# The first six tiles of x transposed by TensorE instead of the DMA queues, with the sine tables moved behind the third tile

**Trace summary.** One profiled execution on the slowest core, in us unless ns is written; L12 is line 12 of the kernel. 1 busy time (PEld: TensorE's weight loads), 2 busy tenths in 40 slices (PEclk: granted clock), 3 DMA queues, 4 the chain that ended last, 5 costly groups with the idle time before them and its releaser, 6 DMA issues.

```text
span 3813.2 us, 55403 instructions; the slowest of 8 cores (3795.0 to 3813.2 us)
## 1 busy us (share of the span) xinstructions
PE 3371.8 (88%) x16900; PEld 1563.9 (41%) x16900; DVE 2003.0 (53%) x3087; ACT 1726.7 (45%) x2668; POOL 519.9 (14%) x293
## 2 busy tenths in 40 slices
PE   1899656778784899999999999999999999999999
PEld 0344333444442344444444444444444444444444
DVE  6578454544415766666667777777765211121211
ACT  3156254666742466776766666666653000000000
POOL 1000000000000123333332333333320000000000
PEclk8999858999997999999999999999999999999999
DMA  9569989887837666666666666666647545454451
GB/s 209 134 194 275 226 244 242 227 236 201 205 66 159 205 192 198 211 199 210 192 191 205 201 214 198 203 213 201 212 155 240 143 123 118 122 133 128 104 138 58
DMA packets 485348, 698.44 MB, mean 183 GB/s; under 512 B 265664, under 2 KB 376256, under 8 KB 463424
## 3 DMA queue, kind: packets, MB, share of 16 engines
q1 hardware_dynamic: 449328, 658.72, 58.8%
q0 software_dynamic: 35728, 36.18, 6.4%
HBM read 575.77 MB, written 94.37 MB: 176 GB/s over the span
## 4 chain that ended last, share of the span: by engine, by line
PE 43%; DVE 16%; DMA 14%; ACT 13%; issue 8%; SPq 4%; DVEq 0%; ACTq 0%; POOL 0%; POOLq 0%
PE bank L855 12%; PE quad L855 12%; DMA h<-arena 9%; DVE arena L1126 5%; PE quad L786 5%; PE bank L770 4%; ACT arena L1318 3%; ACT arena L1260 3%; PE quad L702 3%; ACT arena L1265 3%; PE bank L702 3%; PE bank L750 2%; DMA arena<-wg 2%; DVE arena L996 2%; ACT arena L1360 2%
## 5 line engine op out<-in xcount | busy, mean ns | idle before, releaser
L786 PE MATMUL quad<-arena 128*128 128x512 fp8e4 x5120 | 1154.0, 380 | 80.5 <-ACT arena L1356 62.6
L786 PEld LDWEIGHTS quad<-arena 128*128 128x128 bf16 (+1 forms) x5120 | 493.9, 98 | 713.9 <-issue 140.5
L653 POOL TENSOR_TENSOR arena<-arena 128x1024 fp8e4<-128x1024 fp8e4 x240 | 482.6, 2030 | 1067.1 <-DVE arena L996 583.6
L786 PE MATMUL bank<-arena 128*128 128x512 fp8e4 x2048 | 483.8, 379 | 1.0 <-DVE arena L1176 1.0
L1260 ACT ACTIVATE arena<-arena,wsc 128x1024 int16<-128x1024 f32 x384 | 419.9, 1140 | 79.3 <-DVE arena L996 34.1
L855 PE MATMUL quad<-arena 128*128 128x512 fp8e4 x2048 | 444.6, 379 | 0.0
L855 PE MATMUL bank<-arena 128*128 128x512 fp8e4 x2048 | 444.6, 379 | 0.0
L1230 DVE TENSOR_TENSOR arena<-arena 128x512 bf16<-128x512 bf16 x64 | 27.0, 423 | 691.9 <-ACT arena L1414 661.1
L1356 ACT ACTIVATE arena<-quad 128x512 f32<-128x512 f32 x384 | 225.5, 587 | 262.5 <-DVE bank L1201 195.2
L1360 ACT ACTIVATE arena<-quad,c_ag 128x512 bf16<-128x512 f32 x256 | 176.3, 689 | 280.9 <-PE quad L786 164.6
L786 PEld LDWEIGHTS bank<-arena 128*128 128x128 f16 x2048 | 200.2, 98 | 243.2 <-issue 2.0
(11 more groups left out here) (139 smaller groups left out, 3221.5 us busy)
## 6 DMA issues: line engine op xcount, KB each, us to landing
arena<-wd SPq DMA_DIRECT2D x256, 512.0 KB, 5.7
arena<-wg SPq DMA_DIRECT2D x64, 1024.0 KB, 7.1
arena<-wu SPq DMA_DIRECT2D x64, 1024.0 KB, 6.6
arena<-wg SPq DMA_DIRECT2D x128, 512.0 KB, 5.3
arena<-wu SPq DMA_DIRECT2D x128, 512.0 KB, 5.4
h<-arena SPq DMA_DIRECT2D x256, 128.0 KB, 5.8
arena<-h SPq DMA_DIRECT2D x16, 2048.0 KB, 8.5
arena<-woT POOLq DMA_DIRECT2D x20, 1024.0 KB, 23.8
```

Of the source, the lines that this page charges most:

```text
L653: e.tensor_tensor(wb(nb, out, 2 * j, 1024), wb(nb, a, 2 * j, 1024), wb(nb, b, 2 * j, 1024), ALU.subtract, saturate=False).then_inc(s[sem]. ...
L786: mm = e.matmul(bank(dst), xa(p, a, f), wb(nb, b, f), start=(start and f == 0), stop=(f == 7), skip_group_check=not start)
```

**Starting point.**

| | before |
|---|---|
| time, median of 3 runs | 3972.99 us (3826.17 to 4262.96) |
| time of the profiled execution | 3814.77 us |
| its span, slowest core | 3813.2 us (all cores 3795.0 to 3813.2) |
| TensorE matmul busy | 3371.8 us (88%) |
| VectorE busy | 2003.0 us (53%) |
| ScalarE busy | 1726.7 us (45%) |
| mean granted TensorE clock, slowest core | 0.958 |
| DMA packets, bytes | 485348, 698.44 MB |

**Task.**

```python
xn = layernorm(x)                                    # x: (8, 2048, 2048) f32, one [2048, 2048] slice per core
q_in = clip(round(xn * s), -128, 127) / s            # s = 127 / max|row|
xqkv = q_in @ wqkv.T                                 # 2048 -> 3072: 16 query heads, 4 key, 4 value heads of 128
xq, xk = rope(xq, xk)                                # cos and sin of position * frequency
probs = softmax(causal(xq @ xk.T / sqrt(128)))
a = quant(rmsnorm(probs @ v)) @ wo.T
h = silu(quant(xn) @ ternary(w_gate).T) * (quant(xn) @ ternary(w_up).T)     # 2048 -> 8192
g = silu(quant(rms_norm(h)) @ ternary(w_down).T)
out = x + a * g
```

**Modification.** Three things change, all in the QKV stage. Step X of tiles 0 to 5 is 16 transposes by TensorE against the identity, in two halves of eight that each fill one PSUM bank (6 and 7) as bf16, and ScalarE copies each half to where the DMA transpose wrote it. Units 0 to 35 therefore go through banks 0 to 5 only, later units through all eight. The tables are made after step X of tile 2 rather than ahead of step B of tile 1, and tiles 4 and 5 start one or more places later in the list. The loads of the first two pieces are queued behind the store of unit 29 instead of at the start. Tiles 6 to 15 are transposed by DMA as before. The diff:

```diff
--- before.py
+++ after.py
@@ -54,14 +54,23 @@
 OLOAD = {(qb, o): max(i for i, (z, n) in enumerate(OLOADS) if n == o and z <= qb) for qb in range(4) for o in range(4)}
 
 
+def unit_bank(i):
+
+    return i % 6 if i < 36 else i % 8
+
+
+
+PRIOR = {i: max([j for j in range(i) if unit_bank(j) == unit_bank(i)], default=None) for i in range(len(UNITS))}
+
+
 def qkv_schedule():
 
 
 
-    seq = [("A", 0), ("V", 0), ("B", 0), ("C", 0), ("X", 0), ("mm", 0), ("A", 1), ("V", 1), ("tab",),
+    seq = [("A", 0), ("V", 0), ("B", 0), ("C", 0), ("X", 0), ("mm", 0), ("A", 1), ("V", 1),
            ("B", 1), ("C", 1), ("X", 1), ("mm", 1), ("A", 2), ("V", 2), ("B", 2), ("C", 2), ("X", 2), ("mm", 2),
-           ("A", 3), ("V", 3), ("B", 3), ("C", 3), ("X", 3)]
-    start = {3: 4, 5: 5} | {27 + 6 * k: 6 + k for k in range(8)} | {73: 14, 77: 15}
+           ("tab",), ("A", 3), ("V", 3), ("B", 3), ("C", 3), ("X", 3)]
+    start = {4: 4, 6: 5} | {27 + 6 * k: 6 + k for k in range(8)} | {73: 14, 77: 15}
     k = 0
     for i in range(3, len(UNITS) + 3):
         if i < len(UNITS):
@@ -209,7 +218,7 @@
 
 SEMS = (
     "dve act c_ident c_neg c_norm c_freq c_tpos red sin tab vset "
-    "x_in0 x_in1 xs var rr spb xi xb xT0 xT1 xf_st wq_in0 wq_in1 wq_in2 wq_in3 wq_in4 wq_in5 mm evq evv rot kT_in0 kT_in1 kT_in2 "
+    "x_in0 x_in1 xs var rr spb xi xb xtm xev xT0 xT1 xf_st wq_in0 wq_in1 wq_in2 wq_in3 wq_in4 wq_in5 mm evq evv rot kT_in0 kT_in1 kT_in2 "
     "rq_st0 rq_st1 rq_st2 rq_st3 rq_st4 rq_st5 rq_st6 rq_st7 "
     "pc_in0 pc_in1 pc pcv qh_in0 qh_in1 qh_in2 scm ex pvm pve osq ovar orr oxi oq oT0 oT1 wo_in0 wo_in1 wom woe "
     "sa_st0 sa_st1 sa_st2 sa_st3 wsum wtm wsc "
@@ -389,6 +398,13 @@
             return (wg_d, wu_d)[r % 2][nb][:, ((r // 2) * 4 + j) * 1024:((r // 2) * 4 + j + 1) * 1024]
         return wd_d[p[1] // 2][:, (p[1] % 2) * 1024:(p[1] % 2 + 1) * 1024]
 
+    def transposed(e, s, t):
+
+        if t < 6:
+            e.wait_ge(s["xev"].h, 2 * t + 2)
+        else:
+            e.wait_ge(s[f"xT{t % 2}"].h, (t // 2 - 2) * 16)
+
 
     def sync_program(e, s):
         def load_x(t):
@@ -437,23 +453,20 @@
         e.dma_start(freq, bass.AP(freq_d.tensor, 0, [[0, 128], [1, 64]])).then_inc(s["c_freq"].h, 16)
         e.dma_start(tpos, tpos_d).then_inc(s["c_tpos"].h, 16)
         e.dma_start(neg, neg_d).then_inc(s["c_neg"].h, 16)
-        load_piece(0)
-        load_piece(1)
         for item in QKV:
             if item[0] == "B" and item[1] + 2 < NT:
                 e.wait_ge(s["xi"].h, item[1] + 1)
                 load_x(item[1] + 2)
-            elif item[0] == "X":
+            elif item[0] == "X" and item[1] >= 6:
                 t = item[1]
                 e.wait_ge(s["xb"].h, t + 1)
-                if t >= 6:
-                    e.wait_ge(s["mm"].h, max(i for i, u in enumerate(UNITS) if u[0] == t - 6) + 1)
-                    e.wait_ge(s["xf_st"].h, (t - 5) * 16)
+                e.wait_ge(s["mm"].h, max(i for i, u in enumerate(UNITS) if u[0] == t - 6) + 1)
+                e.wait_ge(s["xf_st"].h, (t - 5) * 16)
                 e.dma_start_transpose(at("xft", XF + (t % 6) * 4096, 2048, BF16).rearrange("p (f n) -> p f n", n=128),
                                       xb(t)).then_inc(s[f"xT{t % 2}"].h, 16)
             elif item[0] == "XS":
                 t = item[1]
-                e.wait_ge(s[f"xT{t % 2}"].h, (t // 2 + 1) * 16)
+                transposed(e, s, t)
                 e.dma_start(xf_d[t], at("xft", XF + (t % 6) * 4096, 2048, BF16)).then_inc(s["xf_st"].h, 16)
             elif item[0] == "tp":
                 i = item[1]
@@ -462,6 +475,9 @@
                 e.wait_ge(s["rot"].h, n)
                 e.dma_start(qk_d[t * 128:(t + 1) * 128, m * 512:(m + 1) * 512], rq(n)).then_inc(
                     s[f"rq_st{n % 8}"].h, 16)
+                if i == 29:
+                    load_piece(0)
+                    load_piece(1)
                 if i == 87:
 
                     e.wait_ge(s["mm"].h, UNITS.index((15, 0)) + 1)
@@ -691,15 +707,30 @@
                 e.wait_ge(s["evv"].h, nv)
 
         for item in QKV:
-            if item[0] == "mm":
+            if item[0] == "X" and item[1] < 6:
+                t = item[1]
+                if t == 0:
+                    e.wait_ge(s["c_ident"].h, 16)
+                e.wait_ge(s["xb"].h, t + 1)
+                for hf in range(2):
+                    if t > 0:
+                        e.wait_ge(s["xev"].h, 2 * t - 1 + hf)
+                    for f in range(8):
+                        mm = e.transpose(banks[6 + hf].ap().bitcast(BF16)[:, f * 128:(f + 1) * 128],
+                                         xb(t)[:, (hf * 8 + f) * 128:(hf * 8 + f + 1) * 128], ident)
+                    mm.then_inc(s["xtm"].h, 1)
+            elif item[0] == "mm":
                 i = item[1]
                 t, m = UNITS[i]
                 e.wait_ge(s[f"wq_in{m}"].h, 32)
-                e.wait_ge(s[f"xT{t % 2}"].h, (t // 2 + 1) * 16)
-                if i >= 8:
-                    evicted(i - 8)
+                transposed(e, s, t)
+                if PRIOR[i] is not None:
+                    evicted(PRIOR[i])
+                elif i >= 36:
+
+                    e.wait_ge(s["xev"].h, 12)
                 for f in range(NF):
-                    mm = e.matmul(bank(i % 8), xf(t, f), wq(m, f), start=(f == 0), stop=(f == NF - 1))
+                    mm = e.matmul(bank(unit_bank(i)), xf(t, f), wq(m, f), start=(f == 0), stop=(f == NF - 1))
                 mm.then_inc(s["mm"].h, 1)
 
         e.wait_ge(s["c_neg"].h, 16)
@@ -926,7 +957,8 @@
                        s["var"])
             elif what == "tab":
                 tables()
-                scale_tables(0)
+                for t in range(3):
+                    scale_tables(t)
             elif what == "B":
                 t = item[1]
                 m, r, t1, t2 = st("c_m", t), st("c_r", t), st("c_t1", t), st("c_t2", t)
@@ -946,7 +978,7 @@
                 c.done(v.tensor_scalar(st("c_bp", t), m, st("c_sp", t), -1.0, ALU.mult, ALU.mult), s["spb"])
                 ax = st("c_ax", t)
                 c.done(v.tensor_single_scalar(ax, t1, INV127, ALU.mult))
-                if t > 0:
+                if t > 2:
                     scale_tables(t)
             elif what == "C":
                 t = item[1]
@@ -963,10 +995,10 @@
                 ct, stb = at("ct", CT + t * 256, 64, F32), at("st", ST + t * 256, 64, F32)
                 v.wait_ge(s["mm"].h, i + 1)
                 c.wait()
-                c.done(v.tensor_tensor(t1, bank(i % 8).rearrange("p (h k n) -> p h k n", k=2, n=64),
+                c.done(v.tensor_tensor(t1, bank(unit_bank(i)).rearrange("p (h k n) -> p h k n", k=2, n=64),
                                        bass.AP(ct.tensor, ct.offset, [ct.ap[0], [0, 4], [0, 2], [1, 64]]), ALU.mult))
                 c.done(v.tensor_tensor(t2.rearrange("p (h k n) -> p h k n", k=2, n=64),
-                                       bank(i % 8).rearrange("p (h k n) -> p h k n", k=2, n=64),
+                                       bank(unit_bank(i)).rearrange("p (h k n) -> p h k n", k=2, n=64),
                                        bass.AP(stb.tensor, stb.offset, [stb.ap[0], [0, 4], [0, 2], [1, 64]]),
                                        ALU.mult), s["evq"])
                 if n > 8:
@@ -1287,18 +1319,26 @@
             elif what == "B":
                 t = item[1]
                 a.wait_ge(s["spb"].h, t + 1)
-                if t >= 2:
-                    a.wait_ge(s[f"xT{t % 2}"].h, (t // 2) * 16)
+                if 2 <= t < 8:
+                    a.wait_ge(s["xtm"].h, 2 * t - 2)
+                elif t >= 8:
+                    transposed(a, s, t - 2)
                 c.wait()
                 c.done(a.activation(xb(t, I16), xt(t), ACT.Identity, bias=st("c_bp", t),
                                     scale=st("c_sp", t)), s["xi"])
+            elif what == "X" and item[1] < 6:
+                t = item[1]
+                for hf in range(2):
+                    a.wait_ge(s["xtm"].h, 2 * t + hf + 1)
+                    c.done(a.activation(at("xfh", XF + t * 4096 + hf * 2048, 1024, BF16),
+                                        banks[6 + hf].ap().bitcast(BF16), ACT.Copy), s["xev"])
             elif what == "rope":
                 i = item[1]
                 t, m = UNITS[i]
                 if m == 5:
                     a.wait_ge(s["mm"].h, i + 1)
                     a.wait_ge(s["vset"].h, 1)
-                    c.done(a.activation(vdst(t), bank(i % 8).rearrange("p (g n) -> p g n", n=128), ACT.Copy,
+                    c.done(a.activation(vdst(t), bank(unit_bank(i)).rearrange("p (g n) -> p g n", n=128), ACT.Copy,
                                         scale=st("c_ax", t)), s["evv"])
             elif what == "piece":
                 sum_piece(item[1])
```

**Predicted.** The prediction took unit 3's start plus about 326 us of TensorE stream as bounding the QKV stage. 20 us gained less 6 and 3 left 11: 3814.8 - 11 = 3804, taken as 3806 us, 8 in 10 between 3786 and 3828.

**Effect.** About level: a run takes 0.39% less time than it did.

Over ten timed executions of each kernel the ratio of the time after to the time before is 0.9961, with a 95% interval from 0.9943 to 0.9978. Some executions of both kernels had one die at a lower mean granted clock and took over 3900 us (the 3972.99 us that stands as median ahead was such a one), so the comparison uses the others: five of before from 3819.90 to 3827.89 us, mean 3823.5, and six of after from 3799.77 to 3814.34 us, mean 3808.5, so 15.0 us less. The verdict at 2% is the same time, and the gain is small but outside the noise.

A forecast was written before the change was run, and what follows sets the result against it.

The forecast's parts named there:

- what bounds the stage: QKV stage: ends when unit 3 starts plus about 326 us of nearly unbroken TensorE stream; later stages queue behind it.
- the earlier start of unit 3: Head of the QKV stage: tile 3 ready near 88 us, so unit 3 starts 20 us earlier than at 108.32.
- The step that failed: Tiles 0 to 3: about 3.5 us added per tile; tile 1 near 41, tile 2 near 57, tables near 72 us.
- The sizes of the parts: Per tile: 16 TensorE transposes, 0.9 to 3.5 us together, and two copies of 1024 columns at about 1.06 us.
- what is given back: TensorE stream at tiles 4 and 5: about 6 us for transposes and copies, 3 us net for VectorE.
- 6 us for the transposes of tiles 4 and 5: QKV stage: transposes and copies of these tiles now stand inside the TensorE stream, costing about 6 us.
- 3 us for VectorE: Tile 4: a wait of 3 us net on VectorE, which does ropes of units 0 to 4 between its steps.
- loads at the start of attention: Start of attention: waits on loads may give a little back, so 3806 us was taken instead of 3804.
- the base: Whole kernel: the forecast starts from 3814.8 us, an execution like the profiled one.
- The strongest way to the other side: Earlier units' weights arrive too late, or tiles 4 and 5 stall TensorE over 20 us: 3825 us; no separate chance.

**Why the time fell, and where the prediction was right and wrong.**

**Main cause.** The gain comes from taking the first six transposes of x away from the DMA engines, where they landed late beside the weight loads. In the kernel before, tile 3 was cast at 73.0 us and its first matmul started at 108.3, released by its DMA transpose: 35.3 us. In the kernel after the cast is at 79.6 us and the matmul at 83.7: 4.1 us. These are the casts of tile 3, before and after, in the timelines of VectorE:

```profile
73.04 0.69 DVE L954 CAST arena<-arena 128x2048 bf16<-128x2048 int16 x1 [3.43 <-ACT arena L1293]
```

```profile
79.56 0.69 DVE L986 CAST arena<-arena 128x2048 bf16<-128x2048 int16 x1 [1.82 <-ACT arena L1327]
```

With the transposes alone moved to TensorE, and the tables and first pieces left as they were, the time was 0.9954 of before (0.9940 to 0.9969), as good as the whole change (0.9961, and 0.9955 when run once more). With the tables and first pieces moved and every transpose left to DMA it was 0.9984 (0.9966 to 1.0001).

**Why the DMA transposes were late.** The same instruction has two prices in the kernel before. These are its issues in the first 110 us, with six weight blocks queued, and from 180 to 430 us, without them (last figure: median us from issue to landing), each with what the engines moved in that stretch:

```profile
DMA packets 21999, 22.93 MB, mean 208 GB/s; under 512 B 9231, under 2 KB 20932, under 8 KB 20932
...
q0 software_dynamic: 11620, 11.72, 69.0%
...
arena<-arena SPq DMA_TRANSPOSE x4, 26.0
```

```profile
DMA packets 43363, 57.39 MB, mean 230 GB/s; under 512 B 30688, under 2 KB 37472, under 8 KB 38752
...
arena<-arena SPq DMA_TRANSPOSE x10, 8.6
```

The engines moved more bytes per second in the second stretch, so the delay doesn't follow from the bytes moved. What is gone there is q0, the queue of GpSimd's weight loads, whose packets took 69% of the time of the 16 engines in the first. In the kernel before with the third and later weight blocks held until tile 3 was transposed, still by DMA, the four transposes of the first 85 us landed in a median of 8.7 us:

```profile
arena<-arena SPq DMA_TRANSPOSE x4, 8.7
```

Tile 3's unit started at 81.1 us on the slowest core. That shows that the weight loads delay the transposes; which property of those loads does it (their queue, their packets or their number) stays open. It also shows the price on the other side: the held loads delayed tiles 4 and 5 so that the kernel took 1.0026 (1.0004 to 1.0048) of before.

**Right: what bounds the stage.** The prediction read the stage as the start of unit 3 plus an almost unbroken stream of 326 us. After, on core 5, it is 415.04 - 83.76 = 331.3 us, and the stream moved as a whole. It also said that later stages follow: in the second profile of the kernel after the stage ends at 416.4 us in the mean of eight cores, against 433.8 before, and these 17.4 us brought a time 15 to 17 us shorter (0.9961 of before, and 0.9955 when run once more).

**Undersized: the earlier start of unit 3.** Forecast 88 us and 20 us gained; measured 83.7 and 24.6. The step that failed charged 3.5 us for transposes and copies to each tile in turn, and let the tables begin only when tile 2 was ready. These are the casts of tiles 1, 2 and 3, first in the kernel after, then in the kernel before with the same late tables and pieces and all transposes by DMA:

```profile
35.97 0.69 DVE L986 CAST arena<-arena 128x2048 bf16<-128x2048 int16 x1 [2.28 <-ACT arena L1327]
...
50.53 0.69 DVE L986 CAST arena<-arena 128x2048 bf16<-128x2048 int16 x1 [2.34 <-ACT arena L1327]
```

```profile
32.82 0.69 DVE L956 CAST arena<-arena 128x2048 bf16<-128x2048 int16 x1 [2.28 <-ACT arena L1295]
...
46.39 0.69 DVE L956 CAST arena<-arena 128x2048 bf16<-128x2048 int16 x1 [4.24 <-ACT arena L1295]
...
75.42 0.69 DVE L956 CAST arena<-arena 128x2048 bf16<-128x2048 int16 x1 [1.82 <-ACT arena L1295]
```

Tile 0 is cast at 20.8 us in both. The transposes and copies held up tile 1 by 3.2 us, and tile 2 by 1.0 us more (its steps also waited for a load of x in the other kernel), but tile 3 by nothing: from the cast of tile 2 to that of tile 3 it is 29.0 us in both, as VectorE works on the tables while TensorE and ScalarE transpose tile 2. So tile 3 was cast 4.2 us later than without the TensorE transposes, not three times 3.5, and then had 4.1 us of its own to its matmul. The sizes of the parts were sound: 16 transposes took 1.87 us (tile 3, granted clock 0.50) and 1.05 us (tile 4, granted clock 1.00), and the two copies together this, in the timeline of ScalarE after:

```profile
22.73 1.94 ACT L1333 ACTIVATE arena<-bank 128x1024 bf16<-128x1024 bf16 x2 [2.05 <-PE bank L719]
```

By the Trainium skill, page "DMA: Bandwidth & Descriptors", section "Alternative transpose paths", a transpose by TensorE goes from SBUF to PSUM and needs an identity in SBUF. The trace agrees, and that is why each tile pays these copies of 1.94 us.

**Oversized: what is given back.** Forecast were 6 us for the transposes of tiles 4 and 5 and 3 us for VectorE. Measured on core 5: from the end of unit 7 at 103.9 to unit 8 at 108.26 is 4.4 us, and from the end of unit 9 to unit 10 at 118.06 some 2.9 us, together 7.3. The hole of 1.91 us that the kernel before had here is gone. So the stage gains about 24.6 + 1.9 - 7.3 = 19.2 us; core 1 before and core 5 after differ by 434.14 - 415.04 = 19.1 us. Some cores gave back more. On core 7 TensorE stood idle for 2.75 us ahead of the transposes of tile 4 where core 5 had 1.49, then 1.84 us on both; its granted clock was 0.50 from 108 to 114 us where core 5 had 1.00, and it started unit 10 at 120.85 instead of 118.06. The prediction had no term for that. Its gain for the stage was 11 us, and it then took off 2 for loads at the start of attention. From the end of the stage to the first matmul of the gate and up products it is 840.5 us before and 840.6 after in the mean of eight cores (842.3 in the second profile), so the first profile shows no such loss and the second at most 2 us.

**Wrong: the base, and luck in the number.** The time of 3806 us lies by the measured mean of 3808.5 by luck, as two misses cancel. It was reckoned from the one profiled execution of 3814.8 us, while the five executions of the kernel before on which the comparison rests have a mean of 3823.5: 8.7 us too low. The forecast gain of 9 us (20, less 6, 3 and 2) was 15.0 in fact: 6 us too small. And set against the 3972.99 us of the table ahead, 3806 would be a fall of 167 us, over 4%, for which the prediction has no term; the measured fall was 0.4%.

**Tables and pieces.** The prediction gave the later tables and pieces no term of their own for the end of the stage, and that was right in sum. With them the stage ends at 415.0 to 417.8 us, and without them, the transposes kept, at 415.9 to 416.9. They are tied to each other: with late tables and early pieces tile 2 is cast later (53.3 to 56.5 us instead of 50.5) and the stage ends at 417.7 to 422.6 us.

**The rivals.** The strongest way to the other side was late weights or stalls of over 20 us at tiles 4 and 5. Weights did hold unit 0 until 28.4 us (5.0 us of waiting), which is far ahead of unit 3 and moved neither tile 3 nor the end of the stage: on another core unit 0 started at 30.6 us and unit 3 at 83.95. The stall at tiles 4 and 5 was 7.3 us, not 20.

**What to carry to other kernels.**

Ask of a slow DMA what else is in the queues, before moving its work: the same transpose landed in 26.0 us beside GpSimd's weight loads and in 8.6 us without them, though the engines moved more bytes then. Moving it to an engine that idles in that stretch pays even with two copies a tile, but read the gain from the unit that starts the unbroken stream, here the fourth, since the first three have slack to wait in. And take the base of a forecast from several executions, when the gain looked for (15 us) is as small as their spread (3814.8 to 3827.9 us).

**What the runs showed of the hardware.**

In one profile of the kernel after, one die had stretches of 5 to 8 us at 0.81 of the clock through a stage of dense matmuls, while the other had the full clock; its four cores ended the stage 8 to 15 us later than those of the other. The Trainium skill, page "TensorE: Matmul & The Clock Gate", section "Seeing it yourself", tells of a peak-current limit that takes a whole die to 13/16 of the clock once three of its cores run dense matmuls, and holds it while the load lasts. The 0.81 on a whole die agrees with it. The holding doesn't, and the measurement decides: here it came and went (0.81 from 279 to 285 us and 1.00 from 287 to 299), and the same load on all eight cores ran at 1.00 in a second profile of the same kernel. Why that die and that execution stays open.

Sixteen TensorE transposes of 128 columns, one behind the other, took 1.05 us with the granted clock at 1.00 (the 2.4 GHz level) and 1.87 us at 0.50 (1.2 GHz), a little over 0.06 and 0.11 us each.

Holding loads back for a few short transfers can cost more than it gives: with the third and later weight blocks held until tile 3 was transposed, the issue of a single DMA transpose took 27.85 us once they were released, against 5.70 us while they were held, and the kernel was no faster (1.0026 of before, 1.0004 to 1.0048).
